# Keys' stage of a four-layer kernel: biases written into PSUM ahead of the matmuls, banks in three pairs, rounding by integer writes

### What is the reference?

```python
def _fq_sym(x, axis):
    s = jnp.max(jnp.abs(x), axis=axis, keepdims=True) / 127.0
    s = jnp.maximum(s, 1e-08)
    q = jnp.clip(jnp.round(x / s), -127.0, 127.0) * s
    return x + jax.lax.stop_gradient(q - x)
B, N, C = x.shape
H, hd = (NUM_HEADS, HEAD_DIM)                 # 16 heads of 16
q = (x @ Wq + bq).reshape(1, B * N, H, hd)
kv = (cond @ Wkv + bkv).reshape(1, -1, 2, H, hd)
k, v = (kv[:, :, 0], kv[:, :, 1])
...
q = _fq_sym(q, axis=-1)
k = _fq_sym(k, axis=-1)
v = _fq_sym(v, axis=2)
attn = jnp.einsum('bhqd,bhkd->bhqk', q, k)
attn = jax.nn.softmax(attn.astype(jnp.float32), axis=-1)
attn = _fq_unsigned(attn, axis=-1)
out = jnp.einsum('bhqk,bhkd->bhqd', attn, v)
out = jnp.transpose(out, (0, 2, 1, 3)).reshape(B, N, C)
return out @ Wp + bp
```

### What does the change do?

The biases of keys and values are written by ScalarE into a pair of banks before the matmuls of its two tiles, which then add to them (`seed`); the bias matmul of each tile, VectorE's addition of the keys' bias, and the preparation of the bias rows in the first layer go. `mark` is a set of matmuls that run once over each pair of banks, ahead of the first such write. The six banks of the products are three pairs, so ScalarE copies two tiles at once; the transposes of both halves share one pair of banks in place of two, half by half. VectorE writes the divided keys as 16-bit integers, then turns these into bfloat16 in place, where it added and subtracted a large number in float32; GpSimd writes the product with the scales back over the keys, which have a ring of three buffers. The first tiles of the keys run between the steps of the layer norm and of the query, and the first context loads wait for one stage less. Left out of the diff: `Norm.tensor` split in two, the calls of the query's parts moved from the program into `Keys3`, and the constant that the bias rows needed.

```diff
-        self.q_ps, self.turn_ps = P.ps[:, 3, 0:D], P.ps[0:self.ROWS, 5, :].bitcast(BF16)
+        self.q_ps, self.turn_ps = P.ps[:, 6, 0:D], P.ps[0:self.ROWS, 7, :].bitcast(BF16)
...
-    BANKS, CTX_RING = (0, 1, 2, 7), 2
-    RING = len(BANKS)
+    PAIRS = B * KN // 2
+    CTX_RING, PAIR_RING, K_RING = 2, 3, 3
...
-        self.kv_ps = [P.ps[0:KP, b, :] for b in self.BANKS]
-        self.turn_ps = [P.ps[:, 3 + 2 * h:5 + 2 * h, 0:self.WIDTH] for h in range(2)]
-        self.vscale_ps = P.ps[:, 7, :]
+        self.kv_ps = [P.ps[0:KP, 2 * r:2 * r + 2, :] for r in range(self.PAIR_RING)]
+        self.turn_ps = P.ps[:, 6:8, 0:self.WIDTH]
+        self.vscale_ps = P.ps[:, 4, :]
...
-        self.k = [s.sb(f"k{r}", [KP, self.TILES, D]) for r in range(2)]
-        self.steps = [s.sb(f"steps{r}", [KP, self.TILES, D]) for r in range(2)]
+        self.k = [None] * self.K_RING
+        for r in (1, 2, 0):
+            self.k[r] = s.sb(f"k{r}", [KP, self.TILES, D])
+        self.whole = [s.sb(f"whole{r}", [KP, self.TILES, D], I16) for r in range(2)]
+        self.steps = [w[:].bitcast(BF16) for w in self.whole]
...
-        sp.wait_ge(self.P.x_done, 7)
+        sp.wait_ge(self.P.x_done, 6)
...
 
-        def turn(s):
-            pe.wait_ge(self.khat_done, s + 1)
+        def mark(pairs):
+
+            for r in pairs:
+                for b in range(2):
+                    last = nc.tensor.matmul(self.kv_ps[r][:, b, :], P.ident16[:, 0:KP], P.ident16[:].unsqueeze(1).broadcast_to([128, 4, 128]),
+                                            start=True, stop=True)
+            last.then_inc(self.marked, 1)
+
+        def project(t):
+            s, j = divmod(t, self.TILES)
+            if j == 0:
+                pe.wait_ge(self.ctx_in[s % self.CTX_RING], 16 * (s // self.CTX_RING + 1))
+            if t % 2 == 0:
+                pe.wait_ge(self.seeded, t // 2 + 1)
+            for c in range(KT):
+                last = nc.tensor.matmul(self.kv_ps[t // 2 % self.PAIR_RING][:, t % 2, :], self.ctx[s % self.CTX_RING][:, c, j * KP:(j + 1) * KP],
+                                        self.wkv[:, c, :], start=False, stop=(c == KT - 1), skip_group_check=True)
+            last.then_inc(self.kv_done, 1)
+
+        def turn(s, h):
+            if h == 0:
+                pe.wait_ge(self.khat_done, s + 1)
+            wait(pe, self.part0_done, 2 * s + h)
+            wait(pe, self.rest_done, 2 * s + h)
+            for j in range(self.TILES):
+                last = nc.tensor.transpose(self.turn_ps[:, j // 3, (j % 3) * KP:(j % 3 + 1) * KP],
+                                           self.k[s % self.K_RING][:, j, h * 128:(h + 1) * 128], P.ident[0:KP, 0:KP])
+            last.then_inc(self.turn_done, 1)
+        pe.wait_ge(P.ident16_ready, 1)
+        mark((0, 1))
+        pe.wait_ge(self.loaded, 32)
+        for t in range(B * KN):
+            s, j = divmod(t, self.TILES)
+            project(t)
+            if t == 1:
+                pe.wait_ge(P.x_done, 7)
+                mark((2,))
+            if t == 3:
+                self.queries.norm.turn(pe)
+            if t == 5:
+                self.queries.tensor(pe)
+            if t == 9:
+                self.queries.turn(pe)
+            if j == 1 and s >= self.LAG:
+                turn(s - self.LAG, 0)
+            if j == 3 and s >= self.LAG:
+                turn(s - self.LAG, 1)
+        for s in range(self.SLABS - self.LAG, self.SLABS):
             for h in range(2):
-                wait(pe, self.part0_done, 2 * (s - 1) + h + 1)
-                wait(pe, self.rest_done, 2 * (s - 1) + h + 1)
-                for j in range(self.TILES):
-                    last = nc.tensor.transpose(self.turn_ps[h][:, j // 3, (j % 3) * KP:(j % 3 + 1) * KP],
-                                               self.steps[s % 2][:, j, h * 128:(h + 1) * 128], P.ident[0:KP, 0:KP])
-                last.then_inc(self.turn_done, 1)
-        pe.wait_ge(P.x_done, 7)
-        pe.wait_ge(self.loaded, 32)
-        pe.wait_ge(self.bias_ready, 1)
-        for s in range(self.SLABS):
-            pe.wait_ge(self.ctx_in[s % self.CTX_RING], 16 * (s // self.CTX_RING + 1))
-            for j in range(self.TILES):
-                t = s * self.TILES + j
-                wait(pe, self.kv_taken, t - self.RING + 1)
-                bank = self.kv_ps[t % self.RING]
-                for c in range(KT):
-                    nc.tensor.matmul(bank, self.ctx[s % self.CTX_RING][:, c, j * KP:(j + 1) * KP], self.wkv[:, c, :], start=(c == 0), stop=False,
-                                     skip_group_check=True)
-                nc.tensor.matmul(bank[:, D:2 * D], self.one_rows[:], self.b_rows[:], start=False, stop=True, skip_group_check=True).then_inc(self.kv_done, 1)
-                if s == 0 and j == 2:
-                    self.queries.turn(pe)
...
 
+        def seed(q):
+
+            wait(act, self.kv_taken, q - self.PAIR_RING + 1)
+            nc.scalar.activation(self.kv_ps[q % self.PAIR_RING], self.bkv[0:KP].unsqueeze(1).broadcast_to([KP, 2, 2 * D]), ACT.Copy).then_inc(self.seeded, 1)
+
+        def take(q):
+            s, i = divmod(q, self.TILES // 2)
+            act.wait_ge(self.kv_done, 2 * q + 2)
+            if i == 0:
+                wait(act, self.turn_done, 2 * (s - self.K_RING + 1))
+            nc.scalar.activation(self.k[s % self.K_RING][:, 2 * i:2 * i + 2, :], self.kv_ps[q % self.PAIR_RING][:, :, 0:D], ACT.Copy)
+            nc.scalar.activation(self.v32[:, 2 * q:2 * q + 2, :], self.kv_ps[q % self.PAIR_RING][:, :, D:2 * D], ACT.Copy).then_inc(self.kv_taken, 1)
+
...
-            nc.scalar.activation(self.part[0][:, h], self.turn_ps[h], ACT.Copy).then_inc(self.part0_done, 1)
+            nc.scalar.activation(self.part[0][:, h], self.turn_ps, ACT.Copy).then_inc(self.part0_done, 1)
...
             nc.scalar.activation(self.part[1][:, h], self.rest[h][:], ACT.Copy).then_inc(self.part1_done, 1)
-        for s in range(self.SLABS):
-            for j in range(self.TILES):
-                t = s * self.TILES + j
-                act.wait_ge(self.kv_done, t + 1)
-                if j == 0:
-                    wait(act, self.steps_done, s - 1)
-                nc.scalar.activation(self.k[s % 2][:, j, :], self.kv_ps[t % self.RING][:, 0:D], ACT.Copy)
-                nc.scalar.activation(self.v32[:, t, :], self.kv_ps[t % self.RING][:, D:2 * D], ACT.Copy).then_inc(self.kv_taken, 1)
-                if s >= self.LAG and j in (1, 2):
-                    first_part(s - self.LAG, j - 1)
-                if s >= self.LAG and j in (4, 5):
-                    second_part(s - self.LAG, j - 4)
+        act.wait_ge(self.loaded, 32)
+        act.wait_ge(self.marked, 1)
+        seed(0)
+        seed(1)
+        self.queries.norm.root(act, ACT.Exp)
+        act.wait_ge(self.marked, 2)
+        seed(2)
+        for q in range(self.PAIRS):
+            s, i = divmod(q, self.TILES // 2)
+            take(q)
+            if q == 1:
+                self.queries.norm.copy(act)
+            if s >= self.LAG and i < 2:
+                first_part(s - self.LAG, i)
+            if q + self.PAIR_RING < self.PAIRS:
+                seed(q + self.PAIR_RING)
+            if s >= self.LAG and i > 0:
+                second_part(s - self.LAG, i - 1)
...
-            steps = self.heads(self.steps[s % 2][:])
-            nc.gpsimd.tensor_tensor(steps, steps, self.wide(self.scale[s % 2]), ALU.mult).then_inc(self.khat_done, 1)
+            nc.gpsimd.tensor_tensor(self.heads(self.k[s % self.K_RING][:]), self.wide(self.scale[s % 2]), self.heads(self.steps[s % 2]), ALU.mult)\
+                .then_inc(self.khat_done, 1)
...
     def vector(self, dve):
         P, nc, link = self.P, self.P.nc, self.P.link
-        nc.vector.memset(self.ones[:], 1.0)
-        link(nc.vector.memset(self.vmax[:], 0.0))
-
-        def rest(s):
-            for h in range(2):
-                dve.wait_ge(self.part0_done, 2 * s + h + 1)
-                wait(dve, self.part2_done, 2 * (s - 1) + h + 1)
-                nc.vector.tensor_tensor(self.rest[h][:], self.turn_ps[h], self.part[0][:, h], ALU.subtract).then_inc(self.rest_done, 1)
-        for s in range(self.SLABS):
-            r = s % 2
-            dve.wait_ge(self.kv_taken, self.TILES * (s + 1))
-            k, steps = self.k[r], self.steps[r]
-            wait(dve, self.khat_done, s - 1)
-            link(nc.vector.tensor_tensor(k[:], k[:], self.bkv[0:KP, 0:D].unsqueeze(1).broadcast_to([KP, self.TILES, D]), ALU.add))
-            link(nc.vector.tensor_reduce(self.scale[r][:], self.heads(k[:]), X_AXIS, ALU.max, apply_absolute_value=True))
-            link(nc.vector.tensor_scalar(self.scale[r][:], self.scale[r][:], 1.0 / 127.0, 1e-8, ALU.mult, ALU.max))
-            link(nc.vector.reciprocal(self.inv[r][:], self.scale[r][:]))
-            wait(dve, self.turn_done, 2 * (s - 1))
-            link(nc.vector.tensor_tensor(self.heads(steps[:]), self.heads(k[:]), self.wide(self.inv[r]), ALU.mult))
```

(93 more changed lines are left out.)

### Where does the old version spend its time?

How to read it: one execution, slowest core, us unless ns; L and a number is a source line. 1 busy time by engine, 2 the same in 40 slices (tenths; PEclk the granted TensorE clock), 3 DMA queues, 4 the chain that set the end, 5 groups by cost and what they waited for, 6 DMA issues and landing times.

```text
span 741.0 us, 11637 instructions; the slowest of 8 cores (730.8 to 741.0 us)
## 1 busy us (share of the span) xinstructions
PE 639.1 (86%) x4274; PEld 345.9 (47%) x4274; DVE 502.4 (68%) x865; ACT 365.8 (49%) x713; POOL 169.1 (23%) x156
## 2 busy tenths in 40 slices
PE   3977777877986899999999999467999999998598
PEld 1554343344774444544444445222555555655333
DVE  1454437041454349999999999987888899994321
ACT  2233331732442335545445454323888889989421
POOL 2000000000000004345344353351333333444000
PEclk9999767869995899999999988755888899999759
DMA  8890040009800312534634534264333333356002
GB/s 243 246 233 13 1 128 1 1 24 244 221 1 5 109 42 73 177 125 133 174 109 149 163 116 134 83 187 127 103 103 87 105 106 105 105 146 239 1 1 89
DMA packets 52274, 82.48 MB, mean 111 GB/s; under 512 B 7368, under 2 KB 39048, under 8 KB 52218
## 3 DMA queue, kind: packets, MB, share of 16 engines
q1 hardware_dynamic: 52218, 81.74, 38.5%
HBM read 63.23 MB, written 18.49 MB: 110 GB/s over the span
## 4 chain that ended last, share of the span: by engine, by line
PE 52%; DVE 35%; DMA 4%; issue 4%; ACT 3%; SPq 2%; DVEq 0%; ACTq 0%
PE banks L1443 13%; PE banks L1465 7%; DVE k_row L1318 5%; PE banks L308 4%; DVE k_k L1309 4%; PE banks L1474 4%; DVE k_rest L1303 4%; DVE k_steps L1314 4%; DVE k_scale L1310 4%; DVE k_vmax L1320 3%; PE banks L1205 3%; PE banks L328 3%; PE banks L926 3%; DVE x_largest L860 2%; PE banks L536 2%
## 5 line engine op out<-in xcount | busy, mean ns | idle before, releaser
L1205 PE MATMUL banks<-k_wkv,k_ctx 128*125 128x512 f32 x384 | 185.7, 617 | 2.6 <-DMA k_ctx<-in_all_ctxT 2.6
L1549 DVE TENSOR_REDUCE x_largest<-banks 128x1 f32<-128x500 f32 x192 | 125.2, 674 | 17.9 <-PE banks L1443 17.8
L1521 ACT ACTIVATE x_steps<-banks,x_bias,q_pair_scale 128x1000 uint16<-128x1000 f32 x96 | 113.9, 1186 | 43.6 <-PE banks L1443 43.0
L1443 PE MATMUL banks<-x_kS,q_qS 96*128 96x500 bf16 x384 | 127.7, 418 | 6.4 <-DMA x_kS<-k_parts 3.8
L1271 POOL TENSOR_TENSOR k_steps<-k_steps,k_scale 125x1536 f32<-125x1536 f32 x16 | 44.9, 2809 | 310.2 <-DVE k_steps L1315 310.2
L1205 PEld LDWEIGHTS banks<-k_wkv,k_ctx 128*125 128x125 f32 x384 | 67.2, 195 | 78.4 <-issue 71.6
L1539 POOL TENSOR_TENSOR x_v_steps<-values,k_row 125x256 f32<-125x256 f32 x96 | 69.5, 726 | 121.7 <-DVE values L1566 121.7
L1242 ACT ACTIVATE k_k<-banks 125x256 f32<-125x256 f32 x96 | 37.0, 386 | 79.6 <-PE banks L1207 79.6
L1465 PE MATMUL banks<-ident,x_steps 128*125 128x128 bf16 x768 | 63.8, 230 | 4.4 <-ACT x_r8T L1531 3.9
L1465 PEld LDWEIGHTS banks<-ident,x_steps 128*125 128x125 bf16 x768 | 61.0, 145 | 13.0 <-issue 6.1
L1443 PEld LDWEIGHTS banks<-x_kS,q_qS 96*128 96x128 bf16 x384 | 34.2, 102 | 40.2 <-DVE x_largest L1549 8.8
(11 more groups left out here) (269 smaller groups left out, 910.3 us busy)
## 6 DMA issues: line engine op xcount, KB each, us to landing
k_parts<-k_part SPq DMA_DIRECT2D x48, 375.0 KB, 4.3
x_kS<-k_parts SPq DMA_DIRECT2D x144, 125.0 KB, 2.6
k_ctx<-in_all_ctxT SPq DMA_DIRECT2D x16, 750.0 KB, 5.6
w_in<-in_f_w_in SPq DMA_DIRECT2D x20, 384.0 KB
w_down<-in_f_w_down SPq DMA_DIRECT2D x20, 192.0 KB
w_in<-in_f_w_in SPq DMA_DIRECT2D x10, 352.0 KB
w_in<-in_f_w_in SPq DMA_DIRECT2D x6, 512.0 KB
w_down<-in_f_w_down SPq DMA_DIRECT2D x10, 176.0 KB
```

What stands on the lines that cost most here:

```text
L1205: nc.tensor.matmul(bank, self.ctx[s % self.CTX_RING][:, c, j * KP:(j + 1) * KP], self.wkv[:, c, :], start=(c == 0), stop=False, skip_group ...
L1443: return nc.tensor.matmul(bank, self.queries.qS[:, g // self.NC, :], slot[:, at:at + KC], start=True, stop=True)
L1521: nc.scalar.activation(self.steps[g % 2][:].rearrange("p (k n) -> p k n", k=2), self.score_ps[g % 2], ACT.Exp, bias=self.bias[:, p % 2:p % ...
L1549: nc.vector.tensor_reduce(self.largest[:, p % 2, 2 * c + k:2 * c + k + 1], self.first_bank(g, k), X_AXIS, ALU.max).then_inc(self.max_done, 1)
```

### How fast was the old version?

| | |
|---|---|
| time, median of 3 runs | 739.47 us (735.64 to 739.75) |
| the profiled execution's own time | 743.05 us |
| span of its slowest core, core 3 | 741.0 us |
| spans of the eight cores | 730.8 to 741.0 us |
| first and last start of the keys' matmuls (L1205) | 256.4 and 468.9 us |
| busy over the span: TensorE, VectorE, ScalarE, GpSimd | 639.1, 502.4, 365.8, 169.1 us |

### What did the forecast say?

VectorE was taken to bound the stage at 13.62 us a slab, TensorE next; 16 x (13.62 - 12.2) = 23 us plus 2 us from early tiles gave 739.5 - 25 = 714.5 us, range 704 to 729 us.

### Did it help?

The kernel now needs 3.0% less time.

The changed kernel takes 0.9698 of the time of the kernel before, 95% interval 0.9653 to 0.9742: some 22 us less of 739.6 us, or 717 us. The profiled execution took 716.97 us and its slowest core, again core 3, 715.2 us, against 743.05 and 741.0 us. Two of four executions of the changed kernel were disturbed on one die (736.6 and 737.6 us); the ratio leaves those out.

The account below looks back on a forecast made before the run.

Parts of the forecast that it names:

- VectorE sets the pace before: Stage of the keys, old kernel: VectorE paces each slab at 13.62 us, idling only 5.6 us there in all; TensorE follows.
- 12.2 us a slab after the change: Stage of the keys, changed kernel: a slab falls from 13.62 to 12.2 us, 23 us over 16 slabs.
- VectorE's list: Per slab after the change: without the 1.84 us bias addition, VectorE needs at most 11.8 us.
- TensorE's sum: Per slab without the bias matmul: six tiles at 1.71 us plus 1.5 us of transposes, 11.8 us.
- Half a microsecond of new waits: Per slab: three engines at 10 to 12 us and one pair of transpose banks leave about half a microsecond of waits.
- The ring: Rival: ScalarE's ordered queue waits in a ring with VectorE and transpose banks; 14.2 us a slab, about 747 us; slower 0.04.
- The lower granted clock: Beside the rival: a fuller TensorE gets a lower clock, doing part of the same slowdown; no size or chance of its own.
- ScalarE at 10 us a slab: Per slab: three bias writes at 1.1 us, six copies at 0.55 us and 3.3 us for four parts, just below the others.
- Rounding through 16 bits costs what the two passes cost: VectorE's rounding of the divided keys in each slab: the 16-bit way costs what two passes cost now.
- Early tiles, 2 us: Before the first slab's scales: tiles ahead of the query's steps save perhaps 4 us, of which 2 us are counted.
- the drain behind the last slab stays as it is: End of the stage, behind the last slab: no change in time, so nothing enters the sum.

### Why was the prediction right, and where one step missed?

The forecast was 714.5 us, with a range from 704 to 729 us; the ratio gives 717 us. A slab below is one of the 16 rounds of six tiles in which the stage works.

**VectorE sets the pace before: right.** The forecast put the slab of before at 13.6 us, VectorE's own list, with TensorE behind. With only VectorE's addition of the keys' bias left out of the old kernel, a slab fell from 13.49 to 12.15 us (mean of the stage) and the kernel took 0.974 of its time. With only the bias matmul left out, a slab fell by 0.08 us, and the one execution took 738.7 us against 739.6 us.

**The main cause of the gain** is that one addition of 1.8 us on VectorE, gone from every slab. With it left out of the old kernel, the time from the update of x ahead of the stage to the values' scales at its end is 218.8 us, in the changed kernel 218.6 us, in the old one 240.3 us. In that run a slab took 12.24 us, TensorE's six tiles and twelve transposes without a gap, and VectorE, now busy for 10.9 us of it, waited. Put back into the changed kernel, it gives all of the gain back (ratio to the kernel before 1.0004, interval 0.9966 to 1.0043). The bias matmul, the pairs of banks, the integer rounding and the early tiles together gained 6.1 us in the slabs and at the start and lost 5.6 us in the drain; which of them did what in the slabs no run tells apart.

**12.2 us a slab after the change: right within 0.2 us.** VectorE's list was put at no more than 11.8 us, the old one less the addition, and is 10.6 us: the running maximum of the values, which took 1.7 us beside GpSimd's subtractions, takes 0.43 us. TensorE's sum was put at 11.8 us and is 11.6 us; the 1.5 us for transposes was busy time, and their step in the order of time is 1.3 us. Half a microsecond of new waits was forecast, and 0.4 us it is: the slab runs at 12.0 us on a ring of waits through ScalarE's copies (1.1 us), VectorE's scales, division and first remainder (6.6 us), and TensorE's second half of the transposes and two tiles (4.3 us). Moving VectorE's first remainder (the float32 difference that frees the transpose banks) ahead of the division gave slabs of 11.6 us, TensorE's sum, and 7.5 us off the stage. That move also took the division away from GpSimd's subtraction, beside which it takes 0.4 us longer, so how much of the ring's excess is the order and how much that meeting stays open. The ring, named as the way to a slower kernel at 14.2 us a slab, is there, but 12.0 us long. The lower granted clock that was named beside it did not come: 1.00 in the changed kernel's slabs on the slowest core (273 to 452 us), 0.96 before (273 to 475 us). 15 steps from slab to slab gave 23.7 us where 23 us were forecast for 16.

**ScalarE at 10 us a slab: right by durations.** Added up they are 3 x (1.03 + 0.60 + 0.59) + 2 x 0.80 + 2 x 0.82 = 9.9 us. The engine is busy for only 8.6 us a slab (128.9 of 179 us), since instructions that follow each other overlap by some 0.1 us: a second copy begins 0.49 us after the first, which takes 0.60 us. It was never the longest.

**Rounding through 16 bits costs what the two passes cost: right as a sum, by two changes that cancel.** The cast takes 0.56 us where the second pass took 0.96 us. The division takes 2.16 us where it took 1.76 us, since it starts while GpSimd still subtracts: over the eight cores all 104 divisions that began beside a subtraction took 2.16 or 2.17 us, and the 24 others 1.74 to 1.76 us. With the addition put back into the changed kernel, which shifts the division past that subtraction, it takes 1.76 us. The Trainium skill, "SBUF — State Buffer", section on SBUF's two separate sides, says that a VectorE instruction with two SBUF inputs and a GpSimd instruction that reads SBUF exclude each other for the whole instruction. By that rule the division would stand still until the subtraction ends, 0.55 us after its start; the trace agrees in kind, with 0.40 us more for the division.

**Early tiles, 2 us: right in size.** The first slab's scales come 4.2 us sooner after x is ready. 1.7 us of that is the addition ahead of them, as the old kernel without it shows, and 2.5 us is left. With the addition in both kernels, put back into the changed one, the difference is 2.4 us. That this is the early tiles is by exclusion; no run of the changed kernel had the tiles late.

**The step that missed: "the drain behind the last slab stays as it is".** The drain is the time from the last slab's scales to the row of the values' scales, with which the attention begins; the forecast gave it nothing, and it grew from 16.2 to 22.1 us. Both halves of the last slabs' transposes now go through one pair of banks, so each half waits for ScalarE's copy and VectorE's remainder of the other, 2.6 and 2.5 us on the slowest core, and the values' row stands behind them in VectorE's list. There the small instructions that work out the scales also meet GpSimd's subtractions and take 1.9 us longer; the shorter running maximum gives 1.3 us back. With the row worked out between the halves, in the changed kernel otherwise as it was, the drain was 15.3 us. The miss hardly shows in the total, and that was luck: the part behind the stage, also taken as unchanged, gave 3.9 us back. Its first pass had waited 3.8 us on the slowest core for the last stored keys, which are in time there once the row comes late. Step by step, where 25 us were forecast, the medians of the cores give 23.7 + 2.5 - 5.9 + 3.9, with 1.7 us for the first slab's addition: 26 us between the two traces. By the ratio it is some 22 us; the traced execution of the kernel before, 743.05 us, lay 3.5 us above that kernel's median.

### What carries over to other kernels?

When the longest list of a stage is shortened, follow one item once around, through every engine and shared buffer, and add that ring up beside the lists: it was 12.0 us here, with no engine's list above 11.6 us. The halved transpose buffer took part in a wait of 0.4 us a slab where other work filled the time, and cost 5.1 us in the drain, where nothing did, so price the drain of a pipeline apart from its steady state. Before a rebuild of a whole stage, try the one removal from the longest list by itself: here it bought as much as the whole rebuild did in that stage.

### What did the runs show of the hardware that was not expected?

A cast of 1536 elements a row from int16 to bfloat16, in place, took 0.56 us on VectorE, where adding and subtracting in float32 on as many took 0.96 us; the product written as int16 took the same 1.76 us as one written as float32. The Trainium skill, "VectorE: DVE Perf Modes", section on the perf-mode tier table, puts a copy of bfloat16 data in SBUF two tiers above a tensor-tensor operation on float32. The cast, which reads int16, and the product, 0.56 and 1.76 us, stand in that order.

ScalarE wrote 1024 float32 columns into two PSUM banks in 1.03 us, and copied 512 columns of two banks out in 0.60 us where two copies of 256 took 2 x 0.39 us: copying by pairs saves 0.17 us each time, 1.0 us a slab, a third of the 3.1 us that the writes of the biases cost.

VectorE's update of the running maximum, 256 columns, took 1.70 us beside GpSimd's subtractions in the old kernel (core 3):

```profile
388.43 3.10 POOL L1267 TENSOR_TENSOR k_part<-k_rest,k_part 128x750 bf16<-128x750 f32 x2
...
390.11 1.70 DVE L1320 TENSOR_TENSOR k_vmax<-k_vmax,k_row 125x256 f32<-125x256 f32 x1
```

It ended 0.28 us after they did. In the changed kernel, where it starts before them, and in the old one without the addition of the keys' bias it took 0.43 us. That old 1.3 us a slab was a part of VectorE's list that no count of operations shows.
